# Where the turned attention values stay: in SBUF or in their PSUM bank

**Profiler page.** How to read it: one execution, slowest core, us unless ns; L and a number is a source line. 1 busy time by engine, 2 the same in 40 slices (tenths; PEclk the granted TensorE clock), 3 DMA queues, 4 the chain that set the end, 5 groups by cost and what they waited for, 6 DMA issues and landing times.

```text
span 130.0 us, 3179 instructions; the slowest of 8 cores (128.8 to 130.0 us)
## 1 busy us (share of the span) xinstructions
PE 119.6 (92%) x1151; PEld 77.0 (59%) x1151; DVE 81.8 (63%) x270; ACT 59.3 (46%) x124; POOL 45.0 (35%) x115
## 2 busy tenths in 40 slices
PE   6969999899999998899999999998899999999990
PEld 2436345575355667655766555556356678988980
DVE  0488867779757740469477689767877522345383
ACT  3024513252173476435554338424445845659340
POOL 3494630959600421532110989127003130100000
PEclk9999999999999999999999999999999999999999
DMA  3899599920000000000000000000000000000001
GB/s 105 160 284 322 160 329 427 284 111 0 8 0 5 0 0 3 0 5 0 0 5 0 3 0 5 0 0 5 0 0 5 0 0 0 0 5 0 0 3 40
DMA packets 2928, 7.39 MB, mean 57 GB/s; under 512 B 916, under 2 KB 1889, under 8 KB 2530
## 3 DMA queue, kind: packets, MB, share of 16 engines
q1 hardware_dynamic: 2770, 7.07, 17.7%
q10 hardware_dynamic: 144, 0.13, 0.3%
HBM read 7.07 MB, written 0.13 MB: 55 GB/s over the span
## 4 chain that ended last, share of the span: by engine, by line
PE 68%; DMA 10%; DVE 9%; ACT 5%; issue 3%; SPq 2%; POOL 1%; ACTq 0%
PE score L1235 13%; DMA WS<-in_ws 10%; PE big L1042 7%; PE misc L1074 7%; PE score L1017 4%; ACT P L600 3%; PE misc L951 3%; PE misc L955 3%; PE big L1166 3%; PE big L1142 3%; PE misc L1097 2%; PE misc L1185 2%; PE big L1061 2%; PE score L955 2%; PE misc L965 2%
## 5 line engine op out<-in xcount | busy, mean ns | idle before, releaser
L1235 PE MATMUL score<-oneb 128*128 128x512 bf16 x107 | 32.0, 402 | 1.0 <-POOL oneb L517 1.0
L448 POOL TENSOR_TENSOR rs<-mv,mhalf 128x1 f32<-128x1 f32 (+1 forms) x18 | 9.9, 551 | 50.7 <-DVE mv L759 50.7
L810 DVE TENSOR_REDUCE mhl<-score 128x4 bf16<-128x308 f32 (+1 forms) x40 | 21.4, 556 | 7.2 <-PE score L1017 6.8
L600 ACT ACTIVATE P<-big 128x1024 f32<-128x1024 f32 (+1 forms) x16 | 15.8, 1019 | 17.5 <-PE big L1061 17.5
L1235 PEld LDWEIGHTS score<-oneb 128*128 128x128 bf16 x107 | 10.5, 105 | 9.7 <-issue 4.5
L559 ACT ACTIVATE hT<-misc,tab 128x128 f32<-128x128 f32 x16 | 7.2, 457 | 17.5 <-PE misc L965 12.8
L1074 PE MATMUL misc<-P,Vp 77*32 77x128 f32 (+1 forms) x320 | 12.4, 278 | 1.3 <-ACT P L600 1.1
L756 DVE BATCH_NORM_STATS2 bst<-misc 128x6 f32<-128x128 f32 x14 | 4.2, 298 | 13.7 <-PE misc L955 8.8
L1074 PEld LDWEIGHTS misc<-P,Vp 77*32 77x32 f32 (+1 forms) x320 | 7.8, 109 | 5.0 <-ACT P L600 3.7
L491 POOL TENSOR_TENSOR GW<-W,G 128x128 f32<-128x128 f32 x22 | 9.6, 459 | 0.2 <-DVE G L726 0.2
L772 DVE TENSOR_SCALAR xn<-xs,mv,rs 128x128 f32<-128x128 f32 x16 | 6.1, 379 | 3.3 <-POOL rs L448 3.3
(11 more groups left out here) (183 smaller groups left out, 237.5 us busy)
## 6 DMA issues: line engine op xcount, KB each, us to landing
WS<-in_ws SPq DMA_DIRECT2D x1, 1536.0 KB, 12.4
W<-in_w SPq DMA_DIRECT2D x1, 1472.0 KB, 18.1
W<-in_w SPq DMA_DIRECT2D x1, 1152.0 KB, 14.6
W<-in_w SPq DMA_DIRECT2D x1, 768.0 KB, 13.2
W<-in_w SPq DMA_DIRECT2D x2, 320.0 KB, 6.4
gb<-in_gb SPq DMA_DIRECT2D x1, 320.0 KB, 12.9
xb<-in_xb SPq DMA_DIRECT2D x1, 320.0 KB, 13.1
xs<-in_x ACTq DMA_DIRECT2D x1, 128.0 KB, 3.3
```

Source lines behind the costliest of these rows:

```text
L448: g.tensor_tensor(rs[0:t, o, s:s + 1], mv[0:t, o, s, 1:2], mhalf[0:t], ALU.pow).then_inc(rstd[s], 1)
L600: nc.scalar.activation(P[s][0:kw, 8 * half:8 * half + 8, :].rearrange("p (g h) q -> p g (h q)", g=4), big[0:kw, :, 2 * half * T:2 * (half ...
L810: v.tensor_reduce(mhl[:, s, 32 * g:32 * g + 4], at(item)[:, 0:4 * kw].rearrange("p (h k) -> p h k", h=4), AX, ALU.max).then_inc(free(item), 1)
L1235: mm(score[:, turn % NB, :].rearrange("p (h k) -> p h k", h=8), oneb[:], oneb[:, 0:64].unsqueeze(1).broadcast_to([128, 8, 64]), start=True ...
```

**Old kernel.**

| what | value |
|---|---|
| time, median of 3 runs (lowest, highest) | 132.39 us (131.63, 147.77) |
| profiled execution: its own time | 131.8 us |
| profiled execution: span of the slowest core (all cores) | 130.0 us (128.8 to 130.0) |
| PE busy | 119.6 us, 92% of the span |
| DVE busy | 81.8 us, 63% |
| ACT busy | 59.3 us, 46% |
| POOL busy | 45.0 us, 35% |
| chain that ended last, share by engine | PE 68%, DMA 10%, DVE 9%, ACT 5% |
| PE on `score<-oneb`, the products of `keep_warm` | 32.0 us, 107 of them |

**Reference program.**

```python
def mha(q, k, v):                       # 16 heads, d = 8
    scores = jnp.einsum('bqhd,bkhd->bhqk', qh, kh) / jnp.sqrt(d)
    attn = jax.nn.softmax(scores, axis=-1)
    return jnp.einsum('bhqk,bkhd->bqhd', attn, vh).reshape(B, Nq, C)
...
x = x + g_msa * (mha(...) @ attn_out_W)
```

**Patch.** The turn no longer writes the SBUF tile `avt` but the second 128 columns of the PSUM bank that it reads; reciprocal and product read from there. The bank's `free` semaphore is now incremented by the product instead of by the turn. A semaphore `heads_turned` orders turn and reciprocal, and the turn back waits for the two banks' releases where it waited for `heads_out`. The tile `avt` goes.

```diff
-        avt, avm = sb("avt", [128, B, 2, T]), sb("avm", [128, B, T])
+        avm = sb("avm", [128, B, T])
...
                 full(dve, item)
-                v.transpose(avt[:, s, i, :], at(item)[:, 0:T]).then_inc(free(item), 1)
-                taken(dve, item)
-                blocks = avt[:, s, i, :].rearrange("p (n c) -> p n c", c=32)
+                v.transpose(at(item)[:, T:2 * T], at(item)[:, 0:T]).then_inc(heads_turned[s], 1)
+                dve.wait_ge(heads_turned[s], 2 * a + i + 1)
+                blocks = at(item)[:, T:2 * T].rearrange("p (n c) -> p n c", c=32)
                 v.reciprocal(rv[:, s, 4 * i:4 * i + 4], blocks[:, :, 16:18]).then_inc(sums_out[s], 1)
                 dve.wait_ge(sums_out[s], 2 * a + i + 1)
...
-                v.tensor_tensor(o, vals, r, ALU.mult).then_inc(heads_out[s], 1)
+                v.tensor_tensor(o, vals, r, ALU.mult).then_inc(free(item), 1)
                 if i == 1:
-                    dve.wait_ge(heads_out[s], 2 * (a + 1))
+                    for half in range(2):
+                        taken(dve, ("av", j, half))
                     v.transpose(oT[:, s, :], avm[:, s, :]).then_inc(heads_back[s], 1)
```

More of the change, by code:

```diff
@@ L336, in build @@
             "rope_done", "q_cast", "qm_ready", "k_ready", "kb_ready", "kx_ready"))
-        sums_out, heads_out, heads_back = (sems(n) for n in ("sums_out", "heads_out", "heads_back"))
+        sums_out, heads_turned, heads_back = (sems(n) for n in ("sums_out", "heads_turned", "heads_back"))
         x_ready = sems("x_ready")
```

**Predicted.** TensorE, busy 92% of the span, was taken as the bound. Waits of about 2.0 us at five sites and 0.1 us elsewhere, 1.9 us of it reaching the end, on about 131.8 us gave 133.7 us, range 132.4 to 135.0 us.

**Outcome.** Run time went up by 4.3%.

The changed kernel takes 137.8 us (median; 137.24 us the fastest run). Its ratio to the kernel before is 1.043, with a 95% interval of 1.039 to 1.047: it is slower, by about 5.6 us where 1.9 us had been forecast. The change run once more on another chip gave 1.044 (1.040 to 1.048).

The account below looks back on a forecast made before the run.

Parts of the forecast that it names:

- the terms of the waits: TensorE's waits for later-released banks: about 2.0 us at five sites, 0.1 us elsewhere; 1.9 us taken to reach the end.
- VectorE's steps keep their durations: In each half on VectorE, turn, reciprocal and product keep number, shapes, order and, as expected, durations.
- five sites: Bank's next user started before the product's end, by 0.28, 0.38, 0.36, 0.39 and 0.36 us; 1.77 us, about 2.0 with release delay.
- the other sites: Elsewhere longer work stands between, or the bank's next user waits for the division anyway; 0.1 us counted.
- The delays on TensorE, added to an undisturbed time, give the time: At the kernel's end, most TensorE delay arrives: 1.9 us on an undisturbed time of about 131.8 us.
- This rival: All ten jobs pay 0.45 us of reciprocal and product on the chain: 4.5 us, 136.3 us; slower by over 2%: chance 0.32.

**Why the prediction was wrong.**

The prediction had the mechanism: the bank is released by the product instead of the turn, and the next item of TensorE on this bank waits. It forecast 133.7 us, within 2%, and the kernel took 137.8 us, a ratio of 1.043. The main cause of the loss is the late release: with the release moved to the product and the values left in SBUF the kernel still loses 3.6% (1.030 to 1.042), and with the release by the reciprocal 1.2%. What failed is the sum: the terms of the waits came out too small, 1.9 us where they measured 3.35 us, and it had no term for what lies beyond the delays of one core, some 2.3 us more.

- *VectorE's steps keep their durations.* Nearly right. Turned into PSUM the turn takes 331 instead of 316 ns, the reciprocal 207 instead of 203, the product 224 instead of 225. The Trainium skill, "VectorE: DVE Perf Modes", in the section on the TRN2 errata, gives 120 fixed cycles for VectorE's operations from PSUM to SBUF and 58 for those from SBUF to SBUF, at 0.96 GHz; by that, as an estimate, reciprocal and product would each take 65 ns more. The measured 4 ns more and 1 ns less decide here.
- *At five sites the next item had taken the bank before the product's end, 1.77 us in all, 2.0 us with 0.05 us each for the way of the release to TensorE.* The sites were right, the size small. The stretches between the starts of fourteen operations of VectorE, one stretch for each job's end, show it: in those that hold the sites (jobs 4, 5, 6, 8, 9 and the MLP behind) the kernel loses 0.51 + 0.47 + 0.48 + 0.47 + 0.09 + 0.34 = 2.36 us. At the sites read, the next item starts 0.07 to 0.12 us after the product's end, not 0.05; with that the five add up to 2.1 to 2.4 us. In job 4 the turn back, which now stands behind two waits, adds 0.07 us.
- *At the other sites 0.1 us.* This step failed outright. Jobs 1, 2, 3 and 7 lose 0.34 + 0.49 + 0.07 + 0.10 = 1.00 us. With the late release in the jobs 0 to 3 and 7 alone the kernel took 133.0 us, 0.7% more (0.2 to 1.2%). Jobs 3 and 7 owe theirs to the second wait ahead of the turn back: with one wait there they lose 0.00 and 0.03 us. For job 2 the rows to see it were in the trace: the second half of the values started ahead of the end of the first half's product, first the kernel before, then after.

```profile
40.01 0.64 PE L1074 MATMUL misc<-P,Vp 77*32 77x128 f32 x16
40.06 0.23 DVE L830 TENSOR_TENSOR avm<-avt,rv 128x64 f32<-128x64 f32 x1
```

```profile
41.07 0.22 DVE L830 TENSOR_TENSOR avm<-misc,rv 128x64 f32<-128x64 f32 x1
...
41.36 0.41 PEld L1075 LDWEIGHTS misc<-P,Vp 77*32 77x32 f32 x16 [0.44 <-issue]
```

- *The delays on TensorE, added to an undisturbed time, give the time.* They don't. The computation of a core grew by 3.35 us (100.20 to 103.55 us, medians of the eight cores, from the first statistics behind an attention to the end of VectorE's last operation); the time grew by some 5.6 us. A part is TensorE's clock on single cores. The kernel now has a hole of 0.3 us in TensorE's work ahead of the turn of job 5's maxima, and in three of four profiles of kernels with the release by the product in all jobs one core of eight ran at 1.2 GHz for some 3 us behind it and came out 1.56 us late in the one followed; the slowest core sets the time. One more product that nobody reads, put into the hole, took the ratio from 1.044 to 1.036 on one chip, about 1.1 us, without shortening the undisturbed cores. A core with the mean clock of such a drop (0.983 to 0.987) stands in 14 of 18 executions of these kernels and in 4 of 30 of the kernel before. The prediction had no term for this. That the clock is what the added product saves is likely and not shown.
- *What stays open.* On the chip on which the change was run once more the time grew by 6.0 us (131.9 to 137.9 us, medians), the span of the median core by 3.6 us, and that of the slowest core by 4.2 us (130.1 to 134.3 us). The rest, 1.7 us, lies outside the span of any core: the time exceeds the slowest core's span by 1.8 us before and 3.5 us after. The excess is no mark of the change alone, as executions of the kernel before on another chip show 1.8 to 3.3 us. The traces do not show what lies there.
- *A loss beyond 2% only if each job pays the 0.45 us of reciprocal and product, 136.3 us.* This rival, with a chance of 0.32 for any loss beyond 2%, was the better picture: six jobs pay 0.34 to 0.51 us in their own stretch, and job 9 pays 0.43 us over two, though it is 3.35 and not 4.5 us in all.

The Trainium skill, "PSUM — Partial Sum Buffer", in the section on bank collisions, says to guard PSUM by bank and quadrant with semaphores, not by address: two engines may not use the same quadrant of a bank at once, even at other columns. No run here shows a collision. By that rule values that stay in a bank over all 128 partitions hold the whole bank, and the release had to move with them. The traces show its price: the turn of the maxima and the transpose of the next norm write 128 columns at the most, and wait until the values in the other columns have been used.

**What to carry to other kernels.**

Moving a buffer into a PSUM bank lengthens the time for which the bank is held; price it at every next user of the bank, all of them, by its start before against the new release plus some 0.1 us, not at the few that catch the eye. Where one engine works in a fixed order and is nearly always busy, as TensorE here with 92%, take such a delay in full. Then look at what the new holes do to TensorE's clock on the slowest core, and at each wait added in front of an operation on the chain. And compare the time with the spans of the cores: a part of a loss can lie outside all of them.

**What the runs showed of the hardware that was not expected.**

In three of four profiles a hole of 0.3 us in TensorE's work stood ahead of some 3 us at 1.2 GHz on one core, while the seven others, with the same hole, kept 2.4 GHz there. A second, already satisfied wait ahead of the turn back on VectorE moved its start from 0.04 to 0.11 us after the end of the operation before, in all ten jobs. VectorE turned a 128x128 block from PSUM into the same PSUM bank in 331 ns, against 316 ns into SBUF.
